# A kernel of four chained attention layers on eight cores: a written order for the middle chain, its end by halves of the queries, 1/sum of the audio attention per partition, and the last layer's cross keys turned later

**Profiler page.** One profiled execution on the slowest core, in us unless ns is written; L12 is line 12 of the kernel. 1 busy time (PEld: TensorE's weight loads), 2 busy tenths in 40 slices (PEclk: granted clock), 3 DMA queues, 4 the chain that ended last, 5 costly groups with the idle time before them and its releaser, 6 DMA issues.

```text
span 323.5 us, 5704 instructions; the slowest of 8 cores (320.6 to 323.5 us)
## 1 busy us (share of the span) xinstructions
PE 279.1 (86%) x2083; PEld 205.7 (64%) x2083; DVE 182.8 (57%) x463; ACT 180.4 (56%) x437; POOL 27.5 (8%) x46
## 2 busy tenths in 40 slices
PE   0687969998989999998999799689778999879985
PEld 0567947876667777775967486565444555666653
DVE  0454786562466777675243756787486776253512
ACT  0434656571247666664361344479528888748672
POOL 5000092000300000000010010000000000000300
PEclk9997997997999999999999999979997999989999
DMA  6993000000000000000000000000000000000000
GB/s 145 294 349 149 3 1 0 2 2 0 0 2 1 0 2 1 2 0 3 2 0 0 0 2 0 1 2 0 3 1 0 2 2 3 0 2 0 3 2 16
DMA packets 2477, 8.06 MB, mean 25 GB/s; under 512 B 721, under 2 KB 1458, under 8 KB 2066
## 3 DMA queue, kind: packets, MB, share of 16 engines
q1 hardware_dynamic: 2450, 7.70, 7.9%
HBM read 7.57 MB, written 0.13 MB: 24 GB/s over the span
## 4 chain that ended last, share of the span: by engine, by line
PE 62%; DVE 15%; ACT 12%; issue 5%; DMA 3%; POOL 1%; SPq 0%; DVEq 0%; POOLq 0%; ACTq 0%
PE heads_out L1034 8%; PE turned L532 7%; ACT query_masks L1110 4%; PE scores L549 3%; PE scores L490 3%; PE chain_bank L617 3%; PE scores L491 3%; PE scores L492 3%; PE turned L933 3%; DMA values<-fold_dram 3%; DVE nmax L1926 2%; PE scores L912 2%; ACT probs_t L1403 2%; PE chain_bank L532 2%; PE heads_out L532 2%
## 5 line engine op out<-in xcount | busy, mean ns | idle before, releaser
L1926 DVE TENSOR_REDUCE nmax<-scores 128x1 f32<-128x512 f32 (+1 forms) x96 | 65.1, 684 | 13.3 <-PE scores L912 8.1
L1383 ACT ACTIVATE probs<-scores,nmax 128x256 f32<-128x256 f32 (+1 forms) x64 | 36.6, 578 | 6.4 <-DVE nmax L1926 6.4
L549 PE MATMUL scores<-wv_hi 128*128 128x512 f32 x141 | 38.5, 409 | 0.0
L532 PE MATMUL turned<-first,probs 128*128 128x128 f32 x192 | 29.1, 274 | 0.7 <-ACT probs L1383 0.7
L549 PEld LDWEIGHTS scores<-wv_hi 128*128 128x128 f32 x141 | 25.5, 191 | 5.1 <-issue 0.7
L1403 ACT ACTIVATE probs_t<-turned 128x512 f32<-128x512 f32 x48 | 26.5, 596 | 3.5 <-PE turned L933 2.5
L1034 PE MATMUL heads_out<-probs_t,values 128*64 128x256 f32 x192 | 25.6, 403 | 2.3 <-issue 2.3
L532 PEld LDWEIGHTS turned<-first,probs 128*128 128x128 f32 x192 | 23.1, 140 | 5.8 <-ACT probs L1383 1.7
L1110 ACT ACTIVATE query_masks<-scores 32x128 fp32r<-32x128 f32 x64 | 17.1, 268 | 10.0 <-PE scores L532 9.5
L1965 DVE TENSOR_TENSOR out_t<-heads_out,scale_t 128x256 f32<-128x256 f32 x16 | 6.8, 425 | 26.8 <-ACT scale_t L1110 26.8
L1110 ACT ACTIVATE scale_t<-heads_out 128x256 f32<-128x256 f32 x16 | 6.2, 385 | 25.7 <-PE heads_out L532 25.7
(11 more groups left out here) (304 smaller groups left out, 586.8 us busy)
## 6 DMA issues: line engine op xcount, KB each, us to landing
kept<-kept_dram SPq DMA_DIRECT2D x1, 1536.0 KB, 23.3
values<-fold_dram SPq DMA_DIRECT2D x1, 1024.0 KB, 9.1
kept<-kept_dram SPq DMA_DIRECT2D x1, 1024.0 KB, 18.8
rows<-rows_dram SPq DMA_DIRECT2D x1, 960.0 KB, 15.4
keys<-fold_dram SPq DMA_DIRECT2D x1, 896.0 KB, 17.0
keys<-late_dram SPq DMA_DIRECT2D x1, 528.0 KB, 14.3
values<-wv_dram SPq DMA_DIRECT2D x1, 512.0 KB, 10.6
late<-late_dram SPq DMA_DIRECT2D x1, 384.0 KB, 19.4
```

Source lines behind the costliest of these rows:

```text
L532: return nc.tensor.transpose(out, in_, ident)
L549: nc.tensor.matmul(SC[2][:, :], split["wv1"][0][:, 0:128], split["wv1"][0][:, 512:1024], start=True, stop=True)
L1383: last = nc.scalar.activation(out, src, ACT.Exp, bias=nmax[:, h * QB + qb:h * QB + qb + 1], accum_out=sums[:, qb, h:h + 1])
L1926: nc.vector.tensor_reduce(nmax[:, at:at + width], src, AX.X, ALU.max, negate=True).then_inc(sem["attention_max"], 1)
```

**Timings so far.**

| | us |
|---|---|
| median of 3 runs (lowest to highest) | 324.57 (324.08 to 325.39) |
| the profiled execution: its time | 325.23 |
| the profiled execution: span of the slowest core | 323.5 |
| spans of the 8 cores | 320.6 to 323.5 |
| busy: TensorE matmul, VectorE, ScalarE, GpSimd | 279.1, 182.8, 180.4, 27.5 |

**Task.**

```python
# layer 0: pre-norm block, 16 heads of 64
h = h + attention(ln1(h), ln1(h)); h = h + attention(ln2(h), ctx)
lin, gate = split(ln3(h) @ w_ff1 + b_ff1); h = h + lin * gelu(gate) @ w_ff2 + b_ff2
# layer 1: one head of 128 over the context ("audio")
Q = ln(h @ W_text + b_text); audio = ctx @ W_audio + b_audio; K = ln(audio)
h = ln(softmax(Q K^T / sqrt(128)) @ audio @ W_out + b_out + h)
# layer 2: 16 heads of 8
h = h + mha(ln1(h), ln1(h)); h = h + mha(ln2(h), ctx); h = h + mlp(ln3(h))
# layer 3: cross attention, 16 heads of 8
q = rotate(rms(h) @ wq); k, v = split(ctx @ wkv); k = rotate(k); q, k = unit(q), unit(k)
return h + softmax(sqrt(8) q k^T) v @ wout
```

**Change tried.** The middle stretch and the stretch after `self2` get their steps from a written list instead of an even spread. The end of `mid1` runs by halves of the queries: `qt0` and `qt1` are now the two query blocks, the key turns `kt0` and `kt1` go to two other banks and ahead of `qt1`. The inverse of layer 1's softmax sums is no longer broadcast, transposed and multiplied in, but applied per partition when the projected output is added to `x`. The four key turns of `keys3` move behind `self2`. The numbers of filler products in the middle chain fall from 82 to 57.

```diff
@@ -137,10 +137,10 @@
     "keys2": "kv0 kv1 kt0 kt1 kt2 kt3",
-    "keys3": "kv0 kv1 krope0 krope1 krope2 krope3 krope4 kroot kunit khigh klow kt0 kt1 kt2 kt3",
+    "keys3": "kv0 kv1 krope0 krope1 krope2 krope3 krope4 kroot kinv kunit khigh klow kt0 kt1 kt2 kt3",
     "mid1": "wo stats hat ln3 l0 l1 down x1_t text "
             "tstats that text_t s0 e0 s1 e1 p0 p1 pv sc wout ostats ohat mstats mhat m1_t "
-            "qkv0 qkv1 high low qt0 qt1 kt0 kt1",
+            "qkv0 qkv1 high low qt0 kt0 kt1 qt1",
     "mid2": "t nat_t wo stats hat m2_t q high low qt",
...
@@ -181,14 +181,33 @@
 ALONE_UNITS = 1000
+def in_order(text):
+    pieces = []
+    for at, word in enumerate(text.split()):
+        chain, step = word.split(".")
+        name, _, s = chain.partition("/")
+        names = STEPS[name].split()
+        n = names.index(step)
+        pieces.append((name, int(s or 0), step if n else None, names[n + 1] if n + 1 < len(names) else None, at, at + 1))
+    return pieces
 PARTS = [
...
     ("cross0", []),
-    ("", [("mid1", 0, None, None, 0, 1000), ("keys2", 0, None, None, 0, 285), ("keys3", 0, None, None, 285, 1000)]),
+    ("", in_order(
+        "mid1.wo mid1.stats keys2.kv0 mid1.hat keys2.kv1 mid1.ln3 keys2.kt0 mid1.l0 mid1.l1 keys2.kt1 mid1.down "
+        "keys2.kt2 mid1.x1_t keys2.kt3 mid1.text mid1.tstats keys3.kv0 keys3.kv1 mid1.that mid1.text_t keys3.krope0 "
+        "keys3.krope1 mid1.s0 mid1.e0 mid1.s1 mid1.e1 mid1.p0 keys3.krope2 mid1.p1 mid1.pv keys3.krope3 keys3.krope4 "
+        "mid1.sc keys3.kroot mid1.wout mid1.ostats keys3.kinv mid1.ohat mid1.mstats keys3.kunit mid1.mhat mid1.m1_t "
+        "keys3.khigh mid1.qkv0 mid1.qkv1 keys3.klow mid1.high mid1.low mid1.qt0 mid1.kt0 mid1.kt1 mid1.qt1")),
     ("self2", [("mid2", 0, None, "m2_t", 16, 21)]),
-    ("", [("mid2", 0, "m2_t", None, 0, 1000), ("mid2", 1, None, "hat", 100, 700), ("mid2", 1, "hat", "m2_t", 900, 1000)]),
+    ("", in_order(
+        "mid2.m2_t mid2/1.t keys3.kt0 keys3.kt1 mid2.q mid2/1.nat_t mid2.high mid2/1.wo mid2.low mid2/1.stats mid2.qt "
+        "keys3.kt2 keys3.kt3 mid2/1.hat")),
     ("cross2", [("mid2", 1, "m2_t", None, 0, 11), ("mid3", 0, None, "hidden", 26, 39)]),
...
@@ -206,7 +225,8 @@
     "self2": [("mid1", 0, "kt0"), ("mid1", 0, "kt1"), ("keys2", 0, "kt2"), ("keys2", 0, "kt3"),
-              ("keys3", 0, "kt2"), ("keys3", 0, "kt3")],
+              ("keys3", 0, "kv0"), ("keys3", 0, "kv1")],
+    "cross2": [("keys3", 0, "kt2"), ("keys3", 0, "kt3")],
 }
...
@@ -231,7 +251,9 @@
         return "aside" if content in ("kv0", "kt0", "kt2") else "beside"
-    spare = s == 1 or content in ("g1", "l1", "s1", "p1", "qkv1", "qt1", "kt1", "v1", "v3")
+    if content in ("kt0", "kt1"):
+        return "first" if content == "kt0" else "second"
+    spare = s == 1 or content in ("g1", "l1", "s1", "p1", "qkv1", "qt1", "v1", "v3")
     return "spare" if spare else "chain"
...
@@ -292,8 +314,8 @@
 IDLE_PRODUCTS = {
-    ("mid1", 0, "ln3"): 14, ("mid1", 0, "down"): 4, ("mid1", 0, "text_t"): 11, ("mid1", 0, "s0"): 2,
-    ("mid1", 0, "pv"): 4, ("mid1", 0, "wout"): 5, ("mid1", 0, "m1_t"): 32, ("mid1", 0, "qkv0"): 2, ("mid1", 0, "qt0"): 8,
+    ("mid1", 0, "ln3"): 7, ("mid1", 0, "down"): 3, ("mid1", 0, "text_t"): 7, ("mid1", 0, "s0"): 2,
+    ("mid1", 0, "pv"): 3, ("mid1", 0, "wout"): 1, ("mid1", 0, "m1_t"): 27, ("mid1", 0, "qkv0"): 2, ("mid1", 0, "qt0"): 5,
     ("mid2", 0, "m2_t"): 1, ("mid2", 0, "q"): 1, ("mid2", 0, "qt"): 5,
...
@@ -638,35 +662,19 @@
                 fills(nc.tensor.matmul(bank_of(key)[:, 0:D], xz[:, of_block(s)], part[w][:, 0:D], start=True, stop=True), key)
-            def turn_block_queries(chain, s):
-                yield "qt"
-                key = chain, s, "qt"
+            def turn_block_queries(chain, s, content="qt"):
+                yield content
+                key = chain, s, content
+                block = block_turned(key)
                 idle_products(key)
-                pe.wait_ge(sem[tag(f"{chain}_q_low", s)], 1)
+                pe.wait_ge(sem[tag(f"{chain}_q_low", block)], 1)
                 pe.wait_ge(sem[tag(f"{chain}_query_pads", s)], 1)
...
                 for g in range(QUADS):
-                    last = transpose(bank_of(key)[:, g * P:(g + 1) * P], q_stack[0][:, s, 4 * g:4 * g + 4, :])
+                    last = transpose(bank_of(key)[:, g * P:(g + 1) * P], q_stack[0][:, block, 4 * g:4 * g + 4, :])
                 fills(last, key)
-            def turn_queries(chain, s):
-                for r in range(2):
-                    yield f"qt{r}"
-                    if r == 0:
-                        idle_products((chain, s, "qt0"))
-                        pe.wait_ge(sem["mid1_q_low0"], 1)
-                        pe.wait_ge(sem["mid1_query_pads0"], 1)
-                    key = chain, s, f"qt{r}"
-                    fill_bank(key)
-                    for g in range(2):
-                        for qb in range(QB):
-                            last = transpose(bank_of(key)[:, g * S + qb * P:g * S + (qb + 1) * P],
-                                             q_stack[s][:, qb, 8 * r + 4 * g:8 * r + 4 * g + 4, :])
-                    last.then_inc(sem[filled(key)], 1)
             def turn_keys(chain, s, r, kb_count):
...
@@ -793,12 +801,8 @@
                     for kb in range(TB):
-                        nc.tensor.matmul(Y[:, 0:S], v1[s][:, kb, :], probs1_t[s][:, kb, :],
-                                         start=(kb == 0), stop=(kb == TB - 1))
-                    pe.wait_ge(sem["l1_rinv"], 1)
-                    for qb in range(QB):
-                        last = transpose(Y[:, S + qb * P:S + (qb + 1) * P], l1_rinv[s][:, qb, :])
+                        last = nc.tensor.matmul(Y[:, 0:S], v1[s][:, kb, :], probs1_t[s][:, kb, :],
+                                                start=(kb == 0), stop=(kb == TB - 1))
                     last.then_inc(sem["chain_bank_filled"], 1)
...
@@ -811,7 +815,7 @@
                         projected(key, qb, bank_of(key)[:, 0:3 * D], "wsa", 3 * D).then_inc(sem[filled(key)], 1)
-                    yield from turn_queries(name, s)
+                    yield from turn_block_queries(name, s, "qt0")
                     for r in range(2):
...
@@ -819,6 +823,7 @@
                         turn_keys(name, s, r, QB)
+                    yield from turn_block_queries(name, s, "qt1")
                 elif name in ("keys2", "keys3"):
...
@@ -834,6 +839,8 @@
                                 pe.wait_ge(sem["keys3_k_low"], 1)
+                                ph = PHASES["self2"]
+                                pe.wait_ge(sem["attention_exp"], ph.at("exp", ph.units))
                             else:
...
@@ -895,9 +902,9 @@
             def wait_masked(ph, g, block):
-                key = ("mid1", 0, f"qt{g // 2}") if ph.name == "self2" else (PHASE_QUERIES[ph.name], block, "qt")
+                key = ("mid1", 0, f"qt{block}") if ph.name == "self2" else (PHASE_QUERIES[ph.name], block, "qt")
                 pe.wait_ge(sem[bank_read(key)], FILL[key])
-                if key[0] == "mid3" or key[:2] == ("mid2", 0):
+                if key[0] == "mid3" or block == 0:
                     pe.wait_ge(sem[tag(f"{PHASE_QUERIES[ph.name]}_masked", block)], 1)
...
@@ -1188,16 +1180,20 @@
                                      scale=cols_of[g][:, 0:1]).then_inc(sem[bank_read(key)], 1)
-            def masked_block(chain, s):
-                yield "qt"
-                key = chain, s, "qt"
+            def masked_block(chain, s, content="qt"):
+                yield content
+                key = chain, s, content
+                block = block_turned(key)
+                alone = block == 1 and chain != "mid3"
+                if key == ("mid1", 0, "qt0"):
+                    act.wait_ge(sem["masks_clear"], 1)
                 act.wait_ge(sem[filled(key)], FILL[key])
-                for i in range(4 if (chain, s) == ("mid2", 1) else 2):
+                for i in range(4 if alone else 2):
                     rows = slice(32 * i, 32 * i + 32)
-                    last = copy(q_mask[:, :, :].rearrange("p (g i) q -> p g i q", i=4)[rows, :, i, of_block(s)],
+                    last = copy(q_mask[:, :, :].rearrange("p (g i) q -> p g i q", i=4)[rows, :, i, of_block(block)],
                                 bank_of(key)[rows, :].rearrange("p (g q) -> p g q", g=QUADS))
-                last.then_inc(sem[bank_read(key) if (chain, s) == ("mid2", 1) else tag(f"{chain}_masked", s)], 1)
+                last.then_inc(sem[bank_read(key) if alone else tag(f"{chain}_masked", block)], 1)
             def table_for(func):
...
@@ -1279,17 +1275,19 @@
                     act.wait_ge(sem[filled((name, s, "pv"))], FILL[name, s, "pv"])
-                    copy(l1_scale[s], Y[:, S:2 * S]).then_inc(sem["l1_scale"], 1)
+                    copy(out_t[s][:, 0, :], Y[:, 0:S]).then_inc(sem["chain_bank_read"], 1)
                     yield "m1_t"
...
                     yield "high"
```

(78 more changed lines are left out.)

**Outcome.**

| | before | after |
|---|---|---|
| median of 4 runs, us (lowest to highest) | 324.84 (324.08 to 325.39) | 315.88 (314.49 to 317.72) |
| the profiled execution: its time, us | 325.23 | 316.53 |
| the profiled execution: span of the slowest core, us | 323.5 | 314.7 |
| spans of the 8 cores, us | 320.6 to 323.5 | 309.2 to 314.7 |

What follows compares the result with a forecast made beforehand. One dependent chain across four engines, and later layers' work queued ahead of its steps, set the time. Terms gave 10.5 us less; about 1 us for late key turns and 1 us for shared waits left net 8.4: 316.2 us, range 313.0 to 320.0.

Steps and rivals of the forecast that it cites:

- The feed-forward's statistics ahead of the key residual: Feed-forward in the middle stretch: statistics start before VectorE's 0.42 us key residual; up to 1.7 us off, 1.1 us counted.
- Two key copies out of the chain's way: Middle stretch: two key copies of 0.7 us, one ahead of the text statistics, move into VectorE's waits; 1.4 us less.
- The rotary products out of the way of layer 1's second maximum: Layer 1: the 0.41 us rotary product and its neighbour no longer delay the second maximum; 0.7 us less.
- The inverse applied per partition: Layer 1: a 0.29 us copy, two transposes and a product go, wider adds give a little back; 1.1 us less.
- square sums and key scaling of the last layer's keys moved into waits: Middle stretch: square sums (0.68 us) and key scaling (0.69 us, with its reciprocal) go into waits; 2.0 us less.
- The end by halves: Chain's end: four mask copies of 2.79 us become two, started about 2 us earlier, key turn beside them; 4.2 us less.
- The late key turns: Before layer 2's cross attention: four key turns join, with two more 0.7 us copies partly hidden; about 1 us given back.
- One more us was taken off for terms that share a wait: Whole sum: another 1 us subtracted from the gain because some terms share the same wait.
- The rival: Middle chain: 25 fewer fillers lower TensorE's clock, about 12 us of matmuls double, time near 328 us; slower given 0.03.

**Why the prediction was right, and which of its terms were not.**

The prediction was 316.2 us, and the kernel took 315.88. The main cause is the one it named: the middle stretch, between layer 0's cross attention and layer 2's self attention, no longer holds chain steps back behind work of later stages. From VectorE's add of the projected output to the first maximum of the self attention it went from 50.88 to 41.20 us on every core. With the even spread and the 82 filler products put back it took 46.12 us, so 4.9 of the 9.7 us are the written order with the filler counts that fit it. With the broadcast inverse put back it took 41.63 us, so 0.4 are the inverse. The rest is the end, from the first key add of layer 2 to that maximum, 10.12 us before and 5.55 after. Most of it the query halves and the later key turns share: with the end by heads (the masks of all queries ahead of the key turns) put back alone the stretch took 45.3 to 45.5 us on seven cores, about 1 us of it by a lower clock, and with the last layer's four key turns put back alone 43.9 us. The two overlap and don't add. About 0.4 us of the end are fillers: with the fewer fillers alone in the kernel before, it took 9.7 us on the four cores whose clock stayed up.

Term by term, each with the gain that was forecast:

- The feed-forward's statistics ahead of the key residual, 1.1 us: the first gated product came 1.30 us sooner (9.13 to 7.83 us after the stretch's start). ScalarE's table load then ended last, as the prediction had it.
- Two key copies out of the chain's way, 1.4 us: by the add of the text projection the gain had grown from 1.30 to 2.93 us, so 1.6 us.
- The rotary products out of the way of layer 1's second maximum, 0.7 us: by the copy of the second turned probabilities the gain was 3.79 us, so 0.9 us. About 0.1 us of it is not the order's: with the even spread and 82 fillers put back, but the new inverse left in, that copy still came 0.14 us sooner than before (26.17 to 26.03).
- The inverse applied per partition, 1.1 us, and square sums and key scaling of the last layer's keys moved into waits, 2.0 us. This is the step that failed: from that copy to the first key add the gain grew only from 3.79 to 5.11 us, so 1.3 us in place of 3.1. Three reasons are shown. The broadcast copy of 0.29 us stood in a wait for TensorE: put back into the changed kernel, it moved the copy behind it by nothing, and the inverse as a whole cost 0.43 us. The square sums had been counted by their row, but they had nearly been hidden already. And the key scaling came beside a GpSimd instruction and lengthened it. The timeline of the kernel before shows both:

```profile
188.48 0.68 DVE L1641 TENSOR_REDUCE k_squares<-rope_tmp 128x64 f32<-128x512 f32 x1
...
188.62 0.71 PE L617 MATMUL chain_bank<-kept,out_t 128*128 128x128 f32 x4
...
189.19 0.20 DVE L1820 TENSOR_SCALAR k_squares<-k_squares 128x64 f32<-128x64 f32 x1
...
189.37 0.42 DVE L1560 TENSOR_TENSOR x<-chain_bank,x 128x256 f32<-128x256 f32 x1
...
193.23 0.55 DVE L1825 RECIPROCAL k_norm<-k_norm 128x64 f32<-128x64 f32 x1
...
194.43 0.48 DVE L1502 BATCH_NORM_STATS2 stats<-x 128x6 f32<-128x128 f32 x2
...
195.54 0.70 POOL L2046 TENSOR_TENSOR rstd<-var_eps,minus_half 128x2 f32<-128x2 f32 x1 [3.53 <-DVE var_eps L1507]
```

  The square sums start at 188.48 us and their lower bound (L1820) ends at 189.39; the add that follows on VectorE (189.37) also had to wait for TensorE's product, 188.62 and 0.71, until 189.33. At most 0.05 us was to be had where the chain of waits credits the square sums with 0.60. The reciprocal and the key scaling did stand ahead of the next statistics (193.23 to 194.43 us), and moving them gained 1.2 us; but beside the key scaling GpSimd's `rstd` took 1.00 us in place of 0.70, which gave 0.3 back.
- The end by halves, 4.2 us: 4.57 us measured (10.12 less 5.55).
- The late key turns were to give back about 1 us: the stretch they moved into, from the self attention's first maximum to that of layer 2's cross attention, took 29.4 us with them and 28.35 without, on the cores whose granted clock stayed at 1.00 there, so about 1.05 us. Against the kernel before, whose one such core took 28.80 us, it grew by only 0.6 us. Its other steps were put in a written order too, and without the late turns 28.35 is 0.45 us less than before. Between the two slowest cores it grew by 0.2 us; the one before had a lower clock there.
- One more us was taken off for terms that share a wait; with it the terms add to 8.5 us, not to the 8.4 that was written. The failed step was 1.8 us too high and the other terms too low by 0.2, 0.2, 0.2 and 0.4 us, so the middle stretch lost 9.7 us against 10.5 forecast. That the us taken off, which no row gave, about covers the 0.8 us left is luck.
- The rival was the clock: 25 fewer fillers might let TensorE's granted clock fall in the chain and cost about 12 us. In the changed kernel it was 1.00 from 160 to 200 us on all cores, so it did not come. The mechanism is real and its size was overstated. In the kernel before with only the fewer fillers, the clock fell to 0.50, half speed, behind a nearly empty wait (TensorE 0.38 us busy in 2 us on the core that ended last), the first gated product came 1.4 to 1.7 us late on seven of eight cores, and the middle stretch was 1.0 to 2.8 us longer. The same 57 fillers kept the clock up only with the written order: with the even spread put back around them the clock fell again.

The Trainium skill, "TensorE: Matmul & The Clock Gate", Part 1, names two states of TensorE's clock gate, half and full rate, and says that how busy TensorE has recently been decides between them. The traces agree: in the stretch above the clock fell to 0.50 and not lower, right after a wait with 0.38 us of work in 2 us.

Two amounts were outside the sum. The slowest core began the changed stretch 1.94 us later than the slowest core before, in code that was not changed. And the tail from the second cross attention's first maximum on, with no edit in it, took 82.6 to 83.7 us after and, on seven of eight cores, 84.5 to 85.8 us before; the eighth took 83.7. With the fewer fillers alone four cores took 83.6 to 83.7 and four 85.6 to 85.7. The granted clock inside the tail tells these cores apart. From 48 to 52 us behind that maximum it was 0.71 on the slowest core before and 1.00 on the slowest core after, and from 52 to 56 us 0.86 and 1.00. Eight products of one shape there, the first row before and the second after:

```profile
288.16 2.02 PE L861 MATMUL queries_m<-xz,kept 128*128 128x128 f32 x8 [0.55 <-ACT xz L1188]
...
280.91 1.16 PE L868 MATMUL queries_m<-xz,kept 128*128 128x128 f32 x8 [0.55 <-ACT xz L1180]
```

VectorE's adds to `x` around them lay 11.3 to 11.9 us apart on the eight cores of these three kernels whose clock fell there, and 10.2 on the other sixteen. So between the slowest cores the shorter tail goes with the clock and not with an edit; why the clock fell there on some cores and not on others stays open, and no run set it there. The two amounts partly cancel (+1.94 and -1.25), so part of the closeness of 316.2 to 315.88 is luck.

**What to carry to other kernels.**

In a chain that hops between engines, look at each engine's queue for work of a later stage that stands ahead of a chain step, and place it in a wait of that engine; here that, with fillers cut to fit, was worth 4.9 of 50.9 us. Before crediting a row with its duration, check what else the step behind it waits for: the second-latest releaser is the limit of the gain (0.05 us in place of 0.60 for the square sums). Filler products are to be counted again whenever waits change: too few cost 1.4 to 1.7 us at one step by the clock in the kernel before, and the same number was enough with the written order.

**What the runs showed of the hardware.**

GpSimd's `rstd` on 128x2 elements took 0.69 to 0.70 us in the kernel before. In the changed kernel it took the same beside a reciprocal of VectorE (188.29 to 188.83 us, one input in SBUF), but 1.00 us, on all eight cores, when it started 0.24 us into VectorE's key scaling of 0.69 us, which reads both inputs from SBUF. The Trainium skill, "SBUF — State Buffer", section "Who interferes with whom", says that a VectorE instruction with two inputs in SBUF contends with a GpSimd instruction that reads SBUF, and one with at most one, outside VectorE's two-port modes, does not. The trace agrees with both; the loss here, 0.30 us, is less than the 0.45 us for which the two overlapped, and VectorE's key scaling took 0.69 us with and without it.

The same chain ran faster with 25 more filler products in it: with the even spread the middle stretch took 46.1 us with 82 fillers and 47.1 to 48.6 us with 57, over the eight cores. The granted clock from 160 to 180 us was 1.00 with 82 and 0.91 to 0.95 with 57.
